# A four-stage transformer block on 8 cores: order of TensorE's and VectorE's work in the mixer's first and last unit of a chunk, and a narrower summary for the last 4 of 16 chunks

### Which function is being tuned?

```python
# mixer (chunked scan, H = 64 heads of 8, 8 groups, state 64)
xBCzA = einsum('bld,ed->ble', input_, in_proj_w)
xBC = silu(causal_conv4(xBC) + bias);  x, Bm, Cm = split(xBC)
dt = softplus(A_log);  x_in = x / dt
Y_diag = (Cm . Bm) * exp(segsum(-dt)) @ X           # inside a chunk
Y_off  = Cm @ state * exp(A_cum)                    # from the chunks before
state  = decay * state + Bm @ (decay_states * X)
out = (y + D * x_in) * silu(z + z_bias) @ out_proj_w.T
x = layernorm(x + out)

# attention: sums over all tokens, states over the tokens before
q, k, v = split(h @ w_q.T), split(h @ w_k.T), split(h @ w_v.T)
sq, sk = elu(q) + 1, elu(k) + 1
rel = n_f.mean(-1)          # a mean of sq over every token of the batch
S = S + sk^T v;  z = z + sk.sum()   # causal state: only tokens before are wanted
```

### Which lines change?

In the mixer, TensorE's unit s = 0 now begins with the transpositions of the next chunk's x (L328) and the decay products (L362), ahead of L312; in the other units the decay products keep their place. VectorE's residual add, which stood in s = 3 behind the taps and behind L814, now stands behind the first of the three taps of that unit, or, in the one unit of four without taps, at the place of the taps. In the summary pass, chunks 12 to 15 make only the queries (256 columns) and their part of the sum; keys, values, and the state's accumulation are made for chunks 0 to 11.

```diff
@@ tensor, mixer
                 c = 4 * i + q
+                if inside(i, 4, q + 1, CHUNKS) and s == 0:
+                    t0 = in_ring(c + 1)
+                    pe.wait_ge(final, 16 * ((c + 1) // 4) + 4)
+                    if c < 0:
+                        pe.wait_ge(rows_in, 32)
+                    wait(pe, state_ready, 8 * (c + 1))
+                    for k in range(4):
+                        mm = nc.tensor.transpose(ps_turn[:, k * P:(k + 1) * P], xbc[:, k, t0:t0 + P], ident[:])
+                    mm.then_inc(xt_done, 1)
+                if s == 0:
+                    next_decay(i, m)
                 if inside(i, 4, q, CHUNKS):
 
                     pe.wait_ge(g_ready, n + 1)
...
                     if s == 0:
-                        pe.wait_ge(final, 16 * grp + 4)
-                        if c < 0:
-                            pe.wait_ge(rows_in, 32)
-                        wait(pe, state_ready, 8 * (c + 1))
-                        for k in range(4):
-                            mm = nc.tensor.transpose(ps_turn[:, k * P:(k + 1) * P], xbc[:, k, tok], ident[:])
-                        mm.then_inc(xt_done, 1)
-
                         if inside(i, 4, q, CHUNKS):
                             pe.wait_ge(stage_read, n + 1)
...
-                if inside(i, 16, m + 2, UNITS):
-                    k = ((m + 2) // 2) % 2
-                    if s % 2 == 0:
-                        pe.wait_ge(parts_in[k], 144 * ((n + 2) // 4 + 1))
-
-                    wait(pe, exp_done, n + 2)
-                    for t in range(2):
-                        g = 2 * (s % 2) + t
-                        mm = nc.tensor.matmul(ps_decay[:, t, :], stat[:, k, g, :], mov[:, k, g * 512:(g + 1) * 512],
-                                              start=True, stop=True)
-                    mm.then_inc(decay_done, 1)
+                if s > 0:
+                    next_decay(i, m)
...
+            def next_decay(i, m):      # the nine lines above, with n and s from i and m
...
@@ vector, mixer
-                if 0 <= n + LEAD - 1 < UNITS and (n + LEAD - 1) % 16 < CONV:
+                convolves = 0 <= n + LEAD - 1 < UNITS and (n + LEAD - 1) % 16 < CONV
+                ends_chunk = inside(i, 4, q - 1, CHUNKS) and s == 3
+                if ends_chunk and not convolves:
+                    add_residual(c - 1)
+                if convolves:
...
                         mm = nc.vector.scalar_tensor_tensor(to, ps_proj[:, tile % 2], conv_w[:, j, 3 - d:4 - d], to, ALU.mult, ALU.add)
                         mm.then_inc(taps if d < 2 else conv_read, 1)
+                        if d == 0 and ends_chunk:
+                            add_residual(c - 1)
...
-                if inside(i, 4, q - 1, CHUNKS) and s == 3:
-                    d = c - 1
-                    if d == 0:
-                        v.wait_ge(parts_out, 16 * TILES)
-                    v.wait_ge(out_done, d + 1)
-                    v.wait_ge(res_in[d % 2], 16 * (d // 2 + 1))
-                    nc.vector.tensor_tensor(u[:, d, 0:D], ps_misc[:, 0:D], x_res[:, d % 2], ALU.add).then_inc(out_read, 1)
...
+            def add_residual(d):
+
+                if d == 0:
+                    v.wait_ge(parts_out, 16 * TILES)
+                v.wait_ge(out_done, d + 1)
+                v.wait_ge(res_in[d % 2], 16 * (d // 2 + 1))
+                nc.vector.tensor_tensor(u[:, d, 0:D], ps_misc[:, 0:D], x_res[:, d % 2], ALU.add).then_inc(out_read, 1)
...
@@ summary pass
+        KEYED = CHUNKS - OWN
...
-                    wait(pe, v_ready, c - 1)
-                    for out, w0, w1 in ((ps_qk[:, j], 0, 2 * D), (ps_v[:, j, 0:D], 2 * D, 3 * D)):
+                    wait(pe, v_ready, min(c - 1, KEYED))
+                    keyed = ((ps_qk[:, j], 0, 2 * D), (ps_v[:, j, 0:D], 2 * D, 3 * D))
+                    for out, w0, w1 in keyed if c < KEYED else ((ps_qk[:, j, 0:D], 0, D),):
...
-                        nc.tensor.matmul(ps_state[:, t * STATE_W:(t + 1) * STATE_W], phi[:, s, D + t * P:D + (t + 1) * P],
-                                         v_ones[:, s, 8 * t:8 * t + 8].rearrange("p h e -> p (h e)"),
-                                         start=first and t == 0, stop=last, skip_group_check=True)
+                        if c - 1 < KEYED:
+                            nc.tensor.matmul(ps_state[:, t * STATE_W:(t + 1) * STATE_W], phi[:, s, D + t * P:D + (t + 1) * P],
+                                             v_ones[:, s, 8 * t:8 * t + 8].rearrange("p h e -> p (h e)"),
+                                             start=first and t == 0, stop=c - 1 == KEYED - 1, skip_group_check=True)
...
-                    nc.scalar.activation(e[:, j], ps_qk[:, j], ACT.Exp)
-                    nc.scalar.activation(r[:, j], ps_qk[:, j], ACT.Relu).then_inc(qk_read, 1)
-                    wait(act, acc_done, c - 1)
-                    nc.scalar.activation(v_ones[:, j, :, 0:HD], ps_v[:, j, 0:D].rearrange("p (h e) -> p h e", e=HD), ACT.Copy,
-                                         scale=before_own[:, c:c + 1]).then_inc(v_ready, 1)
+                    cols = slice(0, 2 * D if c < KEYED else D)
+                    nc.scalar.activation(e[:, j, cols], ps_qk[:, j, cols], ACT.Exp)
+                    nc.scalar.activation(r[:, j, cols], ps_qk[:, j, cols], ACT.Relu).then_inc(qk_read, 1)
+                    if c < KEYED:
+                        wait(act, acc_done, c - 1)
+                        nc.scalar.activation(v_ones[:, j, :, 0:HD], ps_v[:, j, 0:D].rearrange("p (h e) -> p h e", e=HD), ACT.Copy,
+                                             scale=before_own[:, c:c + 1]).then_inc(v_ready, 1)
...
```

More of the change, by code:

```diff
@@ L442, in body @@
                     mm.then_inc(diag_done, 1)
+            def next_decay(i, m):
+                n, s = 16 * i + m, m % 4
+                if inside(i, 16, m + 2, UNITS):
+                    k = ((m + 2) // 2) % 2
+                    if s % 2 == 0:
+                        pe.wait_ge(parts_in[k], 144 * ((n + 2) // 4 + 1))
+                    wait(pe, exp_done, n + 2)
+                    for t in range(2):
+                        g = 2 * (s % 2) + t
+                        mm = nc.tensor.matmul(ps_decay[:, t, :], stat[:, k, g, :], mov[:, k, g * 512:(g + 1) * 512],
+                                              start=True, stop=True)
+                    mm.then_inc(decay_done, 1)
             def scores(t0, odd):
@@ L1242, in _ @@
                     pe.wait_ge(phi_ready, c)
-                    pe.wait_ge(v_ready, c)
-                    pe.wait_ge(ones_ready, c)
+                    if c - 1 < KEYED:
+                        pe.wait_ge(v_ready, c)
+                        pe.wait_ge(ones_ready, c)
                     first, last = c - 1 == 0, c - 1 == CHUNKS - 1
                     for t in range(2):
-                        nc.tensor.matmul(ps_state[:, t * STATE_W:(t + 1) * STATE_W], phi[:, s, D + t * P:D + (t + 1) * P],
-                                         v_ones[:, s, 8 * t:8 * t + 8].rearrange("p h e -> p (h e)"),
-                                         start=first and t == 0, stop=last, skip_group_check=True)
+                        if c - 1 < KEYED:
+                            nc.tensor.matmul(ps_state[:, t * STATE_W:(t + 1) * STATE_W], phi[:, s, D + t * P:D + (t + 1) * P],
+                                             v_ones[:, s, 8 * t:8 * t + 8].rearrange("p h e -> p (h e)"),
+                                             start=first and t == 0, stop=c - 1 == KEYED - 1, skip_group_check=True)
                         m = nc.tensor.matmul(ps_sum[:, t:t + 1], phi[:, s, t * P:(t + 1) * P], ones[:],
@@ L1302, in _ @@
                     rest_of_expert(c - 2)
-                wait(pool, acc_done, c - 1)
-                nc.gpsimd.tensor_copy(v_ones[:, c % 2, :, HD], before_own[:, c:c + 1].broadcast_to([P, NH])).then_inc(ones_ready, 1)
+                if c < KEYED:
+                    wait(pool, acc_done, c - 1)
+                    nc.gpsimd.tensor_copy(v_ones[:, c % 2, :, HD], before_own[:, c:c + 1].broadcast_to([P, NH])).then_inc(ones_ready, 1)
             for x in range(CHUNKS - 2, E1):
@@ L1329, in _ @@
                     wait(v, acc_done, c - 1)
-                    nc.vector.scalar_tensor_tensor(phi[:, j], e[:, j], 1.0, r[:, j], ALU.min, ALU.add).then_inc(phi_ready, 1)
+                    cols = slice(0, 2 * D if c < KEYED else D)
+                    nc.vector.scalar_tensor_tensor(phi[:, j, cols], e[:, j, cols], 1.0, r[:, j, cols], ALU.min, ALU.add).then_inc(phi_ready, 1)
                 if 0 <= c + 2 < CHUNKS:
```

### What did one profiled run look like?

How to read it: one execution, slowest core, us unless ns; L and a number is a source line. 1 busy time by engine, 2 the same in 40 slices (tenths; PEclk the granted TensorE clock), 3 DMA queues, 4 the chain that set the end, 5 groups by cost and what they waited for, 6 DMA issues and landing times. The chain is left out here.

```text
span 777.1 us, 14351 instructions; the slowest of 8 cores (767.1 to 777.1 us)
## 1 busy us (share of the span) xinstructions
PE 638.5 (82%) x5258; PEld 505.1 (65%) x5258; DVE 574.1 (74%) x1165; ACT 364.6 (47%) x649; POOL 345.7 (44%) x303
## 2 busy tenths in 40 slices
PE   6777988998799899889887379987996867498992
PEld 5555666776577677666665358876896754377882
DVE  2895999779888799977675498774985567636555
ACT  3755755566456566555543044431784501242220
POOL 4744765557555566546867040000743316212321
PEclk9998988899789999889979569997998879679998
DMA  8101000000000000004000310003341000000000
GB/s 246 67 20 32 15 12 5 13 13 13 4 11 14 12 15 11 7 10 136 16 12 16 120 60 1 1 1 107 120 133 30 1 2 1 5 1 0 1 1 27
DMA packets 32325, 25.48 MB, mean 33 GB/s; under 512 B 16264, under 2 KB 27972, under 8 KB 32256
## 3 DMA queue, kind: packets, MB, share of 16 engines
q1 hardware_dynamic: 30640, 22.97, 10.3%
q10 hardware_dynamic: 1616, 1.61, 0.6%
HBM read 23.24 MB, written 1.31 MB: 32 GB/s over the span
## 5 line engine op out<-in xcount | busy, mean ns | idle before, releaser
L720 POOL TENSOR_TENSOR mix_decay<-mix_decay,mix_cb 128x512 f32<-128x512 f32 x128 | 170.9, 1358 | 40.6 <-ACT mix_decay L572 23.1
L794 DVE SCALAR_TENSOR_TENSOR mix_xbc<-mix_ps_proj,keep_small,mix_xbc 128x512 f32<-128x512 f32 x144 | 108.0, 750 | 11.4 <-ACT mix_xbc L608 7.0
L572 ACT ACTIVATE mix_decay<-mix_ps_decay 128x1024 f32<-128x1024 f32 x64 | 65.6, 1025 | 48.2 <-PE mix_ps_decay L362 46.5
L74 PE MATMUL mix_ps_proj<-keep_x_hi,keep_w_hi 128*128 128x512 f32 x128 | 65.5, 512 | 13.1 <-DVE mix_xbc L794 11.0
L312 PE MATMUL mix_ps_misc<-mix_decay,mix_x_blocks 128*32 128x128 f32 x1024 | 44.4, 294 | 32.3 <-DVE all_u L852 24.8
L875 DVE TENSOR_TENSOR mix_state<-mix_state,mix_sums 64x256 f32<-64x256 f32 x64 | 44.7, 699 | 18.0 <-PE mix_ps_off L459 16.6
L814 DVE SCALAR_TENSOR_TENSOR mix_xbc<-mix_th,mix_xbc 128x512 f32<-128x512 f32 x48 | 50.5, 1051 | 8.7 <-ACT mix_th L588 8.7
L312 PEld LDWEIGHTS mix_ps_misc<-mix_decay,mix_x_blocks 128*32 128x32 f32 x1024 | 26.1, 114 | 45.1 <-issue 37.0
L75 PE MATMUL mix_ps_proj<-keep_x_lo,keep_w_hi 128*128 128x512 f32 x128 | 55.3, 432 | 0.0
L76 PE MATMUL mix_ps_proj<-keep_x_hi,keep_w_lo 128*128 128x512 f32 x128 | 55.0, 430 | 0.0
L550 ACT ACTIVATE mix_turned_y<-mix_ps_misc 128x256 f32<-128x256 f32 x64 | 24.5, 383 | 56.7 <-PE mix_ps_misc L312 56.2
(11 more groups left out here) (405 smaller groups left out, 1891.8 us busy)
## 6 DMA issues: line engine op xcount, KB each, us to landing
sum_gu_raw<-w_gate_up SPq DMA_DIRECT2D x8, 512.0 KB, 4.1
keep_mov<-parts_scratch SPq DMA_DIRECT2D x192, 4.0 KB
all_u<-x_groups SPq DMA_DIRECT2D x4, 512.0 KB, 10.5
mix_xbc<-w_proj SPq DMA_DIRECT2D x4, 512.0 KB, 10.9
mix_x_res<-x SPq DMA_DIRECT2D x16, 128.0 KB, 2.1
sum_d_raw<-w_down SPq DMA_DIRECT2D x8, 256.0 KB, 4.4
keep_stat<-parts_scratch SPq DMA_DIRECT2D x96, 8.0 KB
mix_xbc<-w1T SPq DMA_DIRECT2D x1, 768.0 KB, 4.9
```

The lines of the kernel that those rows point to most:

```text
L74: nc.tensor.matmul(out, l_hi, r_hi, start=first, stop=False)
L572: nc.scalar.activation(decay[:, m % 2], ps_decay[:], ACT.Exp).then_inc(exp_done, 1)
L720: mm = nc.gpsimd.tensor_tensor(d4[:, t], d4[:, t], cb[:, sc % 2, g:g + 1, :].broadcast_to([P, 8, Q]), ALU.mult)
L794: mm = nc.vector.scalar_tensor_tensor(to, ps_proj[:, tile % 2], conv_w[:, j, 3 - d:4 - d], to, ALU.mult, ALU.add)
```

### How fast was the old version?

| | |
|---|---|
| median of 3 runs | 782.66 us (782.02 to 783.54) |
| profiled execution, its own time | 778.88 us |
| span of its slowest core, core 4 | 777.1 us (cores 767.1 to 777.1) |
| TensorE busy | 638.5 us, 82% |
| VectorE busy | 574.1 us, 74% |
| ScalarE busy | 364.6 us, 47% |
| GpSimd busy | 345.7 us, 44% |
| mean granted clock of core 4 | 0.89 |
| first and last residual add (L852) | 123.3 and 436.4 us, 16 of them |
| the summary's accumulation (L1247) | 544.3 to 592.7 us, 16 chunks |
| VectorE's waits in the mixer (100 to 440 us), by what ended them | residual add for the output projection 11.8 us; L890 for L441 10.5; L875 for L459 9.7; L803 for the sums' exponential 8.8; L814 for the tanh 8.1; L822 for L416 2.9 |

### Did it help?

New time over old: 0.9844, so faster.

| | before | after |
|---|---|---|
| median | 783.1 us (782.02 to 783.74) | 771.5 us |
| ratio | | 0.9844, 95% interval 0.9823 to 0.9865 |
| span of the profiled execution, slowest core | 777.1 us | 770.8 us (core 7; cores 756.4 to 770.8) |
| VectorE busy | 574.1 us | 570.4 us |
| TensorE busy | 638.5 us | 623.1 us |

The kernel is 1.6% faster, 11.6 us by the medians. One of the four executions after the change, 791.1 us, fell in a slower state of the chip, in which four cores show a lower granted clock; the ratios in this document leave such executions out.

What follows compares the result with a forecast made beforehand. TensorE and VectorE were taken to limit the mixer in turns, and TensorE the summary pass. From 782.7 us, 8 us for the mixer and 4 us for the summary left 770.7, predicted as 771 us, range 763 to 779.

Steps and rivals of the forecast that it cites:

- The summary's term: In the summary pass, 256 of 768 columns make ScalarE the limit at about 2.2 us: 4 x 1.0 = 4 us gained.
- The mixer's: In the mixer, TensorE's first unit ends 2 to 3 us earlier; net 0.6 us for each of 14 chunks, about 8 us.
- The step that failed: At the mixer's chunk ends, the residual add ends some 1.5 us earlier, working on TensorE's gap besides the moved work filling it.
- a stall of 0.5 us between two taps: In the mixer, VectorE waits after the first tap, 312.71 us, for the projection, 313.24 us: a loss of 0.5 us.
- The rival: VectorE's stall between taps delays taps, tanh and next tiles, eating the mixer's and summary's gains: 786 us; chance of slower 0.07.
- Its sign for the add: In the mixer, moving the add ahead of work that had covered VectorE's projection waits costs time, 1 us a chunk.
- the cap that the prediction reasoned with: In the mixer, VectorE's work is unchanged; it gets back only part of its waits for sums, tanh and transposed y.
- the predicted 2.2: In the summary pass, ScalarE, with two halved operations and one less, needs about 2.2 us for a narrow chunk.

### Why was the prediction right about the time, and wrong about some of its steps?

**The time.** 771 us was predicted, 771.5 measured, 773.1 in a second measurement, and the range of 763 to 779 held both. The sum was 8 us from the mixer and 4 us from the summary pass. The summary's term was met: with that part alone the kernel took 779.1 us against 783.2 (ratio 0.9949). The mixer's was not: with both of its parts and nothing else the kernel was 4 us faster (ratio 0.9947, interval 0.9916 to 0.9977, so at most 6.6 us), and the mixer's stage became 6.9 us shorter, or 5.4 us by a mark that the change doesn't move (370.7 to 365.3 us, from the first product of the sums). That the total came out within 1 us is therefore in part luck.

**The main cause.** TensorE's new order in the first unit of a chunk. With it alone the kernel took 775.8 us against 783.2 (ratio 0.9898, interval 0.9861 to 0.9935), and the mixer 341.3 us instead of 351.8, or 361.6 instead of 370.7 from the first product of the sums. TensorE used to stand still for about 2 us at each chunk's end, until VectorE had read the output projection out of the shared bank; now the transpositions and decay products run in that gap. That the order did it is shown by the kernel that changes nothing else. How the gain comes about is only in part the closed gap: TensorE's idle time over the mixer fell by 2.0 us, from 49.3 to 47.3, though its waits for the residual add fell from 24.8 us (core 4) to 13.8 us (core 7), because other waits grew; and its busy time, for the same 3376 matmuls in the trace, fell by 7.4 us, from 321.8 to 314.4.

**The step that failed: that the earlier residual add is a second gain.** The prediction counted the gap as closed twice, by filling it and by an add 1.5 us earlier. Each part alone is a gain (8 and 4.5 us by the ratios), but they share the gap, and once the order is changed the earlier add takes time. Without the move, everything else of the change kept, the kernel took 769.6 us against 773.1 for the whole change on the same chip (ratios to the kernel before 0.9812 and 0.9860, whose intervals overlap), and the mixer 341.1 against 344.9 us, a difference that every profile repeats. The prediction named the cost as a stall of 0.5 us between two taps. At a chunk's end read after the change, on core 7, there is none: the first tap ends at 307.83 us and the add is recorded from 307.81; at two other chunks' ends there was one of 0.4 to 0.9 us. The loss is made elsewhere. In the last unit the 1.74 us sum of magnitudes ran, with the add in its old place, ahead of the wait for the projection; with the move it comes behind that wait, and the mixer's tail, from the last product of decay and x to the limits, is 14.6 instead of 13.0 us. With the add back in its old place in the units without taps alone, the tail was 13.2 us and the kernel took 768.8 us. Where the other 2 us are lost is not shown. What the traces offer is three chunks in which VectorE's later last step holds a tanh of ScalarE, the copy that frees the shared bank stands behind that tanh, and TensorE waits 2.52 us at once instead of 1.04 and 0.49 us. But with the add moved only between taps, three of the eight cores had these same waits and took 341.5 us for the mixer against 341.1 without the move (362.7 against 361.5 from the first product of the sums), and the other five, with more time at the lower clock, 343.3 to 344.9 us.

**The rival.** It had the mixer's and the summary's gain eaten by VectorE's stalls, at 786 us. Its sign for the add was right, and VectorE's wait for the projection did grow, on core 5 from 12.4 to 16.8 us; but that is 4.4 us over the whole mixer and not 1 us in each chunk: at the ends of chunks 3 and 7, in units without taps, it grew by 0.7 us each (1.20 to 1.92), in the last unit by 1.2 (5.19 to 6.42), while most adds between taps found the projection ready. The mixer's gain already has this in it.

**What VectorE got back.** The prediction said that VectorE caps the mixer's gain at its own waits for tanh, sums and the transposed y. On core 5 these waits fell from 6.6 to 2.2, 7.8 to 6.1 and 1.1 to 0.4 us, 6.8 us in all, less the 4.4 us for the projection. What is left, about 2 us, agrees with VectorE's idle time over the eight cores, which fell from 65.9 to 64.1 us. It doesn't cover the gain of 5.4 us by the same marks: the rest is that VectorE's 569 instructions were busy for 301.2 instead of 306.1 us, and why is not shown. So the cap that the prediction reasoned with doesn't hold as it stood.

**A term that was missing: the clock.** The prediction took 1.06 us for the decay products and said that this was the lower clock, but counted nothing for the clock itself. Over the mixer TensorE spent 57.2 us at a granted clock of 0.50 before the change, 40.9 us after it and 40.0 us with the new order alone, by the medians of the cores. At 0.50, which is 1.2 GHz of 2.4, the decay products took 1.06 us and not 0.60, and the eight sums 1.87 and not 1.10. The Trainium skill, "TensorE: Matmul & The Clock Gate", Part 1, says that the array's clock is gated between just these two levels by how busy TensorE has recently been; the trace agrees on the levels, 0.50 and 1.00. Cores of one kernel, which run the same program, show what the lower clock goes with: before the change four cores with 56 us of it took 370.2 to 370.8 us for the mixer, and the one with 80 us took 380.1, with TensorE busy for 332.1 us against 319.6 to 321.7; with the add moved only between taps, cores with 39 us took 362.7 and those with 56 us 366.2 to 366.3. That is 0.2 to 0.4 us for each us, so an estimate from these cores is that the 16 to 17 us less are worth 3 to 7 us, beside a gain of 5.4 us with the whole change and 9.1 us with the order alone. It stays an estimate, since no kernel changed the clock alone, and a longer mixer may also be what gives the lower clock more room. It is the first place to look for the part of the gain that the idle times don't cover.

**The summary.** A step between two narrow chunks took 2.08 us instead of 3.17, near the predicted 2.2. On core 4 the last five exponentials followed one another in 8.0 instead of 12.5 us, a gain of 4.6. Behind the last of them 1.5 us are given back: the last product came 4.15 us later instead of 2.68, as TensorE waited 1.74 and 1.18 us for VectorE, which splits experts' weights in between. So the pass became 3.1 us shorter.

### What carries over to other kernels?

When one gap is closed by two means, price the second one with the first in place: here the filler alone gave 8 us and the earlier read alone 4.5, and the read added to the filler cost 3.5. Before a read that waits is moved forward in an in-order queue, look at what ran ahead of that wait: it comes behind the wait, and with it all that hangs on it, on other engines too. When a wait disappears from the list, look at the engine's idle time as a whole, and at its busy time for the same instructions: here, with the whole change, 24.8 us of one wait went and the idle time fell by 1.2 us. Measure a stage between marks that the change doesn't move, on all cores.

### What was not expected of the hardware?

Cores that run the same program at the same time had the lower clock at different places and for different times: in the mixer before the change 56 to 80 us, with the mixer from 370.0 to 380.1 us long. The wait just ahead did not decide it: the same eight matmuls with the sums, behind the same wait of 2.52 us in the same kernel, took 1.97 us on core 0 at a granted clock of 0.50 and 1.10 us on core 2 at 1.00.

An idle engine did not take work that was ready: ScalarE's copy waited from 142.98 us, when its product was done, to 145.06, behind a tanh that did not start until 143.91. The Trainium skill, "PSUM — Partial Sum Buffer", section "Engine vs sequencer instructions", calls the queues of ScalarE, VectorE and GpSimd strict first in, first out; the trace agrees, with the copy 2.1 us later than its product at this place.
